# A state-space layer and a routed FFN in one kernel: another order of the steps in the sequence loop

### What does this kernel compute?

```python
x = u                                         # (8, 1024, 128)
zxbcdt = layernorm(x) @ in_proj_w             # z 256, x/B/C 512, dt 4
xBC = silu(causal_conv1d(xBC, conv_w, conv_b))     # 4 taps
dt  = softplus(dt + dt_bias);  A = -exp(A_log)
# scan by chunks: L = exp(segsum(dt * A)); diag and off-diag part
y = einsum(scores * L, X) + einsum(C, states, exp(A_cum)) + D * x
g = y * silu(z)
g = g * rsqrt(mean(g * g) + EPS) * norm_w
x = x + layernorm(g @ out_proj_w)
# second layer: 8 experts, top 2 by sigmoid scores, and a shared one
x = x + layernorm(experts(layernorm(x)) + shared(layernorm(x)))
```

### Which lines change?

The list `STEPS` has another order. The same steps stand in it, and no instruction's operands change. "exp 4" moves from chunk 0 to behind "square 1", "exp 9" to "exp 11" move forward by a few steps each, and "exp 11" is now ahead of "silu 1", so that "silu 1", "silu 3", "job 5" and "silu 2" have no Exp between them. "upd" and "state" change places in some chunks ("upd 6" ahead of "state 6"; but "state 1" ahead of "upd 1"). "square 0" goes behind chunk 5, "job 3" keeps its place behind "chain 0", and "job 5" goes ahead of "back 1".

```diff
--- before.py
+++ after.py
@@ -228,19 +228,19 @@
 
         STEPS = [
             ('job', 0),
-            ('chunk', 0), ('exp', 4), ('conv', 0),
-            ('chunk', 1), ('conv', 1), ('state', 0), ('conv', 2), ('square', 1), ('sum', 1), ('upd', 0),
+            ('chunk', 0), ('conv', 0),
+            ('chunk', 1), ('conv', 1), ('state', 0), ('conv', 2), ('square', 1), ('exp', 4), ('sum', 1), ('upd', 0),
             ('outproj', 1), ('exp', 5),
-            ('chunk', 2), ('ms', 1), ('exp', 6), ('chain', 1), ('job', 1), ('conv', 3), ('upd', 1), ('state', 1),
-            ('conv', 4), ('conv', 5), ('exp', 7), ('exp', 8), ('newton', 1),
-            ('chunk', 3), ('silu', 0), ('state', 2), ('upd', 2), ('job', 4), ('state', 3), ('apply', 1), ('gate', 0),
-            ('chunk', 4), ('job', 2), ('upd', 3), ('square', 0), ('x1', 1), ('back', 0), ('conv', 6),
-            ('chunk', 5), ('exp', 9), ('upd', 4), ('sum', 0), ('conv', 7), ('state', 4), ('outproj', 0), ('conv', 8),
-            ('ms', 0), ('chain', 0), ('job', 3),
-            ('chunk', 6), ('exp', 10), ('conv', 9), ('silu', 1), ('conv', 10), ('logits', 0), ('upd', 5), ('exp', 11),
+            ('chunk', 2), ('ms', 1), ('exp', 6), ('job', 1), ('chain', 1), ('state', 1), ('upd', 1), ('newton', 1),
+            ('conv', 3), ('conv', 4), ('conv', 5), ('exp', 7), ('exp', 8), ('silu', 0), ('apply', 1), ('state', 2),
+            ('chunk', 3), ('upd', 2), ('job', 4), ('state', 3), ('gate', 0),
+            ('chunk', 4), ('job', 2), ('upd', 3), ('conv', 6), ('x1', 1), ('back', 0), ('exp', 9),
+            ('chunk', 5), ('conv', 7), ('square', 0), ('upd', 4), ('conv', 8), ('state', 4), ('outproj', 0),
+            ('sum', 0), ('exp', 10), ('ms', 0), ('chain', 0), ('job', 3),
+            ('chunk', 6), ('conv', 9), ('exp', 11), ('silu', 1), ('upd', 5), ('conv', 10), ('logits', 0),
             ('newton', 0), ('apply', 0), ('state', 5), ('conv', 11),
-            ('chunk', 7), ('silu', 3), ('state', 6), ('upd', 6), ('back', 1), ('job', 5), ('silu', 2), ('state', 7),
-            ('gate', 1), ('logits', 1), ('x1', 0),
+            ('chunk', 7), ('silu', 3), ('upd', 6), ('state', 6), ('job', 5), ('back', 1), ('state', 7), ('logits', 1),
+            ('gate', 1), ('silu', 2), ('x1', 0),
         ]
```

### Where does the old version spend its time?

The page is one execution under the profiler, slowest core; times in us unless marked ns, Lnnn a source line. Parts: engine busy times, 40 slices in busy tenths (PEclk is TensorE's granted clock), DMA queues, the critical chain, the costliest instruction groups (busy, mean ns, idle before and its releaser), DMA issues.

```text
span 609.4 us, 10669 instructions
## 1 busy us (share of the span) xinstructions
PE 496.2 (81%) x3297; PEld 348.2 (57%) x3326; DVE 446.0 (73%) x1311; ACT 362.0 (59%) x612; POOL 349.3 (57%) x797
## 2 busy tenths in 40 slices
PE   0788337978988988888888898878996899999993
PEld 0567114645665665665665665655765577767773
DVE  5782508878978978978978978965873777777655
ACT  0774555495685685685776776763343666556651
POOL 2856004557667667657757757748666355565444
PEclk9997559999999999999999999985996999999997
DMA  9500030120120220121121021020503656755641
GB/s 249 120 2 6 13 135 2 53 89 2 72 88 3 70 89 6 67 89 31 42 88 55 19 89 53 19 87 29 134 18 83 139 136 158 175 149 140 146 119 52
DMA packets 43666, 47.49 MB, mean 78 GB/s; under 512 B 7403, under 2 KB 25884, under 8 KB 43611
## 3 DMA queue, kind: packets, MB, share of 16 engines
q1 hardware_dynamic: 42363, 46.35, 27.6%
q10 hardware_dynamic: 1248, 0.48, 0.3%
HBM read 37.73 MB, written 4.78 MB: 70 GB/s over the span
## 4 chain that ended last, share of the span: by engine, by line
PE 33%; DVE 24%; POOL 15%; issue 12%; ACT 12%; DMA 3%; SPq 1%; DVEq 0%; POOLq 0%; ACTq 0%
PE proj L1360 9%; DVE xbc L1032 7%; PE proj L1414 6%; PE ys_bank L1441 4%; DVE st L925 3%; PE sx_bank L1441 3%; POOL xn_tile L830 3%; DVE LE L1020 3%; PE ys_bank L1342 2%; POOL LE L804 2%; ACT on L644 2%; ACT xbc L616 2%; DVE gbuf L1046 2%; DVE mv L928 1%; DVE Xdt L1013 1%
## 5 line engine op out<-in xcount | busy, mean ns | idle before, releaser
L1032 DVE SCALAR_TENSOR_TENSOR xbc<-proj,cw,xbc 128x1021 f32<-128x1021 f32 (+2 forms) x90 | 114.9, 1277 | 14.4 <-ACT xbc L616 13.2
L1360 PE MATMUL proj<-xT_all,w_in 128*128 128x512 f32 x180 | 91.8, 635 | 10.8 <-DVE xbc L1032 8.0
L811 POOL TENSOR_TENSOR Xw<-Xdt,dec_all 128x256 f32<-128x256 f32 x56 | 34.5, 615 | 108.2 <-DVE Xdt L1013 108.0
L681 ACT ACTIVATE exp_bank<-proj,b 128x512 f32<-128x512 f32 x64 | 42.4, 663 | 50.7 <-PE proj L1414 39.6
L804 POOL TENSOR_TENSOR LE<-LE,xbc 128x512 f32<-128x512 f32 x56 | 71.4, 1274 | 0.0
L1414 PE MATMUL proj<-xT_all,w 128*128 128x512 f32 x128 | 64.7, 605 | 1.8 <-ACT exp_bank L681 1.7
L616 ACT ACTIVATE xbc<-proj,cb,cw 128x1024 f32<-128x1024 f32 x30 | 36.2, 1206 | 49.7 <-PE proj L1360 49.7
L1046 DVE SCALAR_TENSOR_TENSOR gbuf<-xbc,dskip,ys_bank 128x128 f32<-128x128 f32 x128 | 38.3, 340 | 30.4 <-PE ys_bank L1342 30.4
L1342 PE MATMUL ys_bank<-LE,Xdt 128*64 128x128 f32 x512 | 52.8, 290 | 8.3 <-POOL LE L804 4.2
L1360 PEld LDWEIGHTS proj<-xT_all,w_in 128*128 128x128 f32 x180 | 32.2, 199 | 39.3 <-issue 23.5
L605 ACT ACTIVATE LE<-exp_bank 128x512 f32<-128x512 f32 x64 | 38.2, 597 | 23.5 <-PE exp_bank L1307 22.7
(11 more groups left out here) (212 smaller groups left out, 1235.9 us busy)
## 6 DMA issues: line engine op xcount, KB each, us to landing
LE<-e_rows SPq DMA_DIRECT2D x8, 1024.0 KB, 5.5
zs<-gates SPq DMA_DIRECT2D x16, 512.0 KB, 6.0
LE<-gates SPq DMA_DIRECT2D x16, 512.0 KB, 6.9
LE<-e_rows SPq DMA_DIRECT2D x8, 768.0 KB, 4.2
x_all<-in_u SPq DMA_DIRECT2D x16, 256.0 KB, 5.9
x_all<-on SPq DMA_DIRECT2D x16, 256.0 KB, 4.3
out_dram<-LE SPq DMA_DIRECT2D x15, 256.0 KB, 2.4
csl<-cs_rows SPq DMA_DIRECT2D x48, 4.0 KB
```

The source lines that it names most:

```text
L681: nc.scalar.activation(hbuf[j % 2], src[:, :], ACT.Gelu, bias=b1[:, j:j + 1]).then_inc(S["gelu_done"], 1)
L1032: nc.vector.scalar_tensor_tensor(y, seq_cols[pair_of(s, JOBS.index(c))][:, 0:SEQ - late], cw[:, c, i:i + 1], y, ALU.mult, ALU.add).then_in ...
L1360: last = mm(seq_pair[pair_of(s, k)][:, m, :], w_in[:, col:col + P], xT_all[:, at:at + MW], start=True, stop=True)
```

### How long did it take before?

| what | value |
|---|---|
| median of 3 runs | 612.13 us (611.88 to 613.03) |
| the profiled execution, its own time | 611.26 us |
| its span in the trace | 609.4 us |
| stretch 184 to 246 us: busy PE / DVE / ACT / POOL | 53.13 / 52.09 / 41.38 / 42.11 of 62 us |
| stretch 246 to 308 us: busy PE / DVE / ACT / POOL | 53.56 / 53.43 / 44.43 / 43.23 of 62 us |
| granted TensorE clock in both stretches | 1.00 of full speed |
| GpSimd's last Newton instruction of that turn (L824) | starts at 259.05 us, lasts 0.20 us |

### What happened to the run time?

The kernel now needs 0.81% less time.

The changed kernel takes 607.41 us (median of 7 runs, 604.67 to 608.98), the kernel before 611.88 us (7 runs, 610.36 to 614.75): a ratio of 0.9919, interval 0.9892 to 0.9946, or 4.5 us by the medians.

What follows compares the result with a forecast made beforehand. No engine is full; a path crossing VectorE, GpSimd and TensorE holds each turn. Gain 0.78 less loss 0.3, about 0.5 us a turn, 7 x 0.5 = 3.5 us, gave 608.6 us, range 602.5 to 613.0.

Steps and rivals of the forecast that it cites:

- Most of the path stays: Across a turn: VectorE's statistics, GpSimd's Newton steps and product, TensorE's state step keep their work and order; no size given.
- Little of the two loads is on the path, 0.3 us: ScalarE, each turn: two 1.28 us table loads go, 2.56 us, but only 0.3 us held the scaling of apply 0.
- With job 5 ahead of 'back 1' the state step can follow the product at once, 0.78 us a turn: TensorE, turn's end: chunk 7's state step no longer waits behind job 5's projection, gaining 263.55 - 262.77 = 0.78 us a turn.
- 0.3 us a turn lost at chunk 6, since square 0 and with it job 3's projection come later: Chunk 6: later square 0 delays its sum and ms 0, with job 3's projection behind them; estimated loss 0.3 us a turn.
- The job step: TensorE, turn's end: job 5 ahead of back 1 lets the state step follow GpSimd's product, 0.78 us in each of 7 turns.

### Why the time was predicted right and one of its causes was not

**Main cause.** The gain comes from two moves. Exp 11 went ahead of silu 1 (exp 9 and 10 went forward with it), which takes away two of ScalarE's table loads at the end of a turn. Job 5's projection went ahead of "back 1" (the transposes and the read-out of the normalised half sequence), which pays only once the loads are gone. The exp moves alone, in the old list, gave 608.83 us against 611.72, and 2.84 us less over the seven turns in the trace; both moves together gave 607.38 us and 4.10 us less. The whole change gave 607.41 us and 4.56 us less; the rest of the reorder shows only in the first turn, with about 0.5 us. Job 5 ahead of "back 1" alone made the kernel slower: 614.12 us, 2.28 us more over the turns.

**Size and direction: right.** The forecast was 608.6 us, 3.5 us below the 612.13 measured until then; 607.41 us was measured, 4.5 us below its partner of 611.88. The range of 602.5 to 613.0 holds it. That the two sizes agree this well is in part luck, as several terms were off and offset each other.

**"Most of the path stays": right.** The path from VectorE's statistics over GpSimd's Newton steps to the state steps of chunks 3 and 7 was said to stay. From VectorE's output behind state 3 to GpSimd's product for chunk 7 the trace has 19.24 us before (242.26 to 261.50) and 19.25 after (240.91 to 260.16). From state 7 to the next state 3 it has 22.3 us in both.

**"Little of the two loads is on the path, 0.3 us": the step that failed.** It looked only at the load at 257.77 (times of the kernel before), which stands ahead of the scaling of "apply 0". Two things were missed. First, in the first turn nothing of the previous sequence is worked on, and the load at 128.08 stands straight on the chain: load, silu 3, job 5's read-out, then the next job 0. The exp moves alone shortened that turn from 41.82 to 40.27 us. Second, the load at 261.25 had no cost in a middle turn of the kernel before, because there "back 1" came ahead of job 5. ScalarE in the kernel before, with the read-out of "back 1" (xT_all) ahead of job 5's (zs):

```profile
261.25 1.28 ACT L624 ACT_TABLE_LOAD   x1
262.54 1.06 ACT L624 ACTIVATE xbc<-xbc 128x1024 f32<-128x1024 f32 x1
263.50 0.58 ACT L650 ACTIVATE xT_all<-tail_bank 128x512 f32<-128x512 f32 x1
263.98 1.02 ACT L620 ACTIVATE zs<-proj 128x1024 f32<-128x1024 f32 x1
```

The first of the two read-outs ended at 264.08, and the logits started at 264.51, behind the state step. With the order reversed, job 5's read-out comes first on ScalarE and pushes that of "back 1" behind it, so the load's 1.28 us reach the logits, job 0 and the next chunk 0. With job 5 first and the loads kept, a later turn took 45.22 us against 44.67. In the new list with exp 11 put back behind logits 0, which brings the loads back, it took 44.97 against 44.24 in the three of five turns that kept the full clock. The slack of a load must be read in the new order.

**"With job 5 ahead of 'back 1' the state step can follow the product at once, 0.78 us a turn": right mechanism, too large.** By the timeline the state step of chunk 7 started 263.48 - 262.77 = 0.71 us behind the product before, and 261.69 - 261.43 = 0.26 us after. That 0.26 us between two engines stays, so 0.45 us were to be had. With the loads kept, job 5's move gained that much before state 7 and lost 0.98 us behind it, so it pays only without them. The sum also took it seven times, but the first turn has no "back 1": job 5's move alone left it at 41.83 us against 41.82.

**"0.3 us a turn lost at chunk 6, since square 0 and with it job 3's projection come later": the delay came, the loss did not.** Counted from VectorE's output behind state 3, job 3's projection started at 9.16 us before and 9.45 after, 0.29 later. But chunk 6's first VectorE instruction came at 12.33 and 12.34 us: VectorE was still busy with its statistics. The term was sized well and lay off the path.

**How the errors met.** Six later turns of about 0.43 us make 2.6 us, and the first turn gave 2.0, of which 1.55 came with the exp moves alone; the forecast had seven of 0.5. The job step was too large by 7 x 0.78 - 6 x 0.45 = 2.8 us. The loss of 7 x 0.3 = 2.1 us that did not come and the 2.0 us of the first turn, which the sum left out, made up for it, starting from the forecast's 7 x 0.48 = 3.4 us: 3.4 - 2.8 + 2.1 + 2.0 = 4.7 us, where 4.56 came in the turns.

**The page beside it.** The Trainium skill, page "ScalarE: Activation LUTs", section "What ACT_TABLE_LOAD costs", puts a switch of table sets at about 1283 ns for the load and 1380 ns for a drain, 2.66 us in all. The trace agrees with the load, 1.28 us, and not with the sum: before, the instruction ahead of silu 3's load ended at 260.93 + 0.30 = 261.23 and the silu started at 262.54, 1.31 us later. Without a load the silu started at 259.48, 0.13 us before its predecessor's end at 259.61. So a switch takes 1.31 + 0.13 = 1.44 us here. The measurement decides.

### What carries over to other kernels?

When one list sets the order on every engine, moving a step for one engine moves its read-out on the others: follow each moved step to the engine that frees its bank, and ask what stands ahead of it there. Grouping functions of one table paid here at the joint between turns, where ScalarE's read-outs gate the next turn; the four loads a turn that stay were not tried. A reorder that needs such grouping should be tried with it, since alone it may cost time (614.12 us) though it is worth 1.2 us in company. Look at the first turn of a loop apart from the middle ones, and look at the granted clock turn by turn before a mean over turns is put down to one cause.

### What was not expected of the hardware?

**ScalarE takes its work in the order of the list, ready or not.** With job 5 alone moved ahead of "back 1", the transposes of "back 1" ended at 264.52, yet ScalarE read them out only at 266.02, behind silu 3 and job 5's read-out. The Trainium skill, page "PSUM — Partial Sum Buffer", section "Engine vs sequencer instructions", calls the queues of ScalarE, VectorE and GpSimd strict FIFO. The trace agrees.

**TensorE's granted clock fell inside the loop in one kernel.** It is the new list with exp 11 put back behind logits 0. In stretches of 4 us from 100 to 396 us the clock was 1.00 of full speed in all seven traces, but for four stretches of this one: 0.74 and 0.84 from 220 to 228 us, 0.76 and 0.82 from 312 to 320. At the bottom it was at 0.50, that is 1.2 GHz. Job 0's projection took 3.54 and 3.38 us there instead of 1.96, and these two turns took 46.67 and 46.64 us instead of 44.97. Ahead of the first fall TensorE had waited 0.74 us for a read-out, but it waited 0.73 us in a turn that kept its clock, so what brought the fall is not shown.

**The start of the turns differs from execution to execution.** All seven kernels have the same steps up to the first chunk 0, yet it came at 92.03 us (the kernel before) to 94.62 us (both moves together). The clock is a part of it. The kernel before was granted 0.64 and 1.00 from 88 to 92 and from 92 to 96 us, the kernel after 0.50 in both, that is 1.2 GHz, behind more than 9 us in which TensorE waited for a DMA. From the start of job 0's projection to the first chunk 0 they took 3.86 us (88.17 to 92.03) and 4.72 us (88.82 to 93.54). The other 0.65 us of the 1.51 between them were there before that projection. So up to 2.6 us of a span can be luck, which is why the turns were compared from chunk 0 on.
